# One 8-bit adjacency mask per tile, turned by TensorE in place, in the loading stage of a four-layer graph network

## What was changed

The second, 16-bit form of the mask is gone. VectorE makes one mask per tile, straight into `no_edge`, as the byte 64 where there is no edge: one instruction that compares and multiplies. The byte 64, read as an 8-bit float, is 2.0. TensorE takes those bytes from `no_edge` as the stationary operand of an ordinary matmul against the identity, which writes float32 into four banks of PSUM, and ScalarE scales by half of `NEG`. The copies on ScalarE and the second masks on VectorE fall away, and with them their semaphores: a mask now waits for its tile's load alone. The loops of the stage are unrolled, ScalarE loads its table for the square root ahead of its loop in place of behind it, and the row statistics of x stand between the masks of tiles 13, 14 and 15 in place of behind tile 15. Layer 3 scales the mask by 1/64 more. Layer 2's use of `no_edge` keeps its instruction.

```diff
@@ -42,6 +42,9 @@
 UNIT_DOWN = 0.5 / UNIT_UP ** 2
 TINY = 2.0 ** -40
 LN2 = float(np.log(2.0))
+
+
+MASK_U8 = 64
 
 
 BYTE_BITS = (2.0 ** 6, 2.0 ** 14, 2.0 ** 22, 2.0 ** 29)
@@ -153,26 +156,21 @@
         ab = at(A_F + 14336, [2, D], F32)
         wtmp = at(A_F + 16384, [2 * D], F32)
         adjb = [at(o, [N], I32) for o in (A_UB, A_XB, A_R3 + 8192, A_G)]
-        bb = [at(A_R3 + 4096 * b, [N], BF16) for b in range(2)]
         diag_save = at(A_D, [T, P], U8)
 
         w_ld, x_ld = sem("weights_loaded"), sem("x_loaded")
         adj_ld = [sem(f"adj_loaded{b}") for b in range(4)]
         consts_ok, wmax_ok, wall_ok = sem("consts_ok"), sem("weight_max"), sem("weight_max_all")
-        bb_ok, m_ok, tp_ok, mt_ok = sem("mask_tile"), sem("mask_kept"), sem("mask_turned"), sem("mask_T_kept")
-        wp, m_odd = sem("weight_prep"), sem("mask_kept_odd")
+        m_ok, tp_ok, mt_ok = sem("mask_kept"), sem("mask_turned"), sem("mask_T_kept")
+        wp = sem("weight_prep")
         dg = sem("diagonal")
-        gate, gate_sp = sem("act_gate"), sem("sync_gate")
+        gate = sem("act_gate")
 
         def load_sync(sp):
-            with sp.Fori(0, T // 4) as i:
-                for b in range(4):
-                    sp.wait_ge(bb_ok, i * 4 + b + 1)
-                    sp.sem_inc(gate_sp, 1)
-                    if b % 2 == 1:
-                        sp.wait_ge(m_odd, i * 2 + b // 2 + 1)
-                        sp.sem_inc(gate_sp, 1)
-                    sp.dma_start(adjb[b], adj_t[:, bass.ds(i * 4 + b, 1), :]).then_inc(adj_ld[b], 16)
+            for n in range(T):
+                if n >= 4:
+                    sp.wait_ge(m_ok, n - 3)
+                sp.dma_start(adjb[n % 4], adj_t[:, n:n + 1, :]).then_inc(adj_ld[n % 4], 16)
 
         def load_weights(eng):
             for i, w in enumerate(weights):
@@ -203,31 +201,25 @@
 
         def load_tensor(pe):
             pe.wait_ge(consts_ok, 3)
-            pe.sem_inc(tp_ok, 2)
-            with pe.Fori(0, T // 2) as i:
-                for b in range(2):
-                    pe.wait_ge(bb_ok, i * 2 + b + 5)
-                    pe.wait_ge(mt_ok, i * 2 + b + 1)
-                    for j in range(T):
-                        last = pe.transpose(tp(b, BF16)[:, P * j:P * j + P], bb[b][:, P * j:P * j + P], ident[:])
-                    last.then_inc(tp_ok, 1)
+            for n in range(T):
+                pe.wait_ge(m_ok, n + 1)
+                if n >= 2:
+                    pe.wait_ge(mt_ok, n - 1)
+                rows = no_edge[:, n].bitcast(F8)
+                for j in range(T):
+                    last = pe.matmul(psum[:, 4 * (n % 2) + j // TC, P * (j % TC):P * (j % TC) + P], rows[:, P * j:P * j + P],
+                                     ident[:], start=True, stop=True)
+                last.then_inc(tp_ok, 1)
 
         def load_scalar(act):
             load_weights(act)
-            act.sem_inc(mt_ok, 2)
-            act.sem_inc(m_ok, 1)
-            with act.Fori(0, T // 4) as i:
-                for b in range(4):
-                    if b % 2 == 0:
-                        act.wait_ge(bb_ok, i * 4 + b + 5)
-                        act.sem_inc(gate, 1)
-                        act.activation(no_edge[:, bass.ds(i * 4 + b, 1), :].rearrange("p a j -> p (a j)"), bb[0],
-                                       ACT.Copy).then_inc(m_ok, 1)
-                    act.wait_ge(tp_ok, i * 4 + b + 3)
-                    act.sem_inc(gate, 1)
-                    act.activation(no_edge_T[:, :, bass.ds(i * 512 + b * P, P)],
-                                   tp(b % 2, BF16).rearrange("p (j i) -> p j i", j=T), ACT.Copy, scale=NEG
-                                   ).then_inc(mt_ok, 1)
+            act.wait_ge(consts_ok, 1)
+            sqrt_table(act)
+            for n in range(T):
+                act.wait_ge(tp_ok, n + 1)
+                act.activation(no_edge_T[:, :, P * n:P * n + P],
+                               psum[:, 4 * (n % 2):4 * (n % 2) + 4, :].rearrange("p a (j i) -> p (a j) i", i=P),
+                               ACT.Copy, scale=NEG / 2.0).then_inc(mt_ok, 1)
 
         def load_vector(dve):
             count = [0]
@@ -237,20 +229,11 @@
                 ins.then_inc(wp, 1)
                 dve.wait_ge(wp, count[0])
 
-            dve.sem_inc(bb_ok, 4)
-            dve.sem_inc(m_odd, 2)
-
             def mask_tiles(first, last):
 
                 for n in range(first, last):
-                    i, b = n // 4, n % 4
-                    dve.wait_ge(adj_ld[b], i * 16 + 16)
-                    dve.wait_ge(tp_ok, n + 1)
-                    if b % 2 == 0:
-                        dve.wait_ge(m_ok, i * 2 + b // 2 + 1)
-                    else:
-                        dve.tensor_scalar(no_edge[:, n], adjb[b], 0, None, ALU.is_le).then_inc(m_odd, 1)
-                    dve.tensor_scalar(bb[b % 2], adjb[b], 0, None, ALU.is_le).then_inc(bb_ok, 1)
+                    dve.wait_ge(adj_ld[n % 4], 16 * (n // 4 + 1))
+                    dve.tensor_scalar(no_edge[:, n], adjb[n % 4], 0, MASK_U8, ALU.is_le, ALU.mult).then_inc(m_ok, 1)
             mask_tiles(0, 4)
             dve.wait_ge(w_ld, 16 * 14)
             step(dve.tensor_reduce(wmax[:, 0:7], wraw.rearrange("p w k o -> p w (k o)"), AX_X, ALU.max,
@@ -293,18 +276,22 @@
             split_weights(((W0, ws0), (WNB, ws1[:, :, :, 0:D])))
             mask_tiles(10, 12)
             split_weights(((WLINE, ws1[:, :, :, D:]), (W2, ws2[:, :, :, 0:D])))
-            mask_tiles(12, 14)
+            mask_tiles(12, 13)
             split_weights(((WQ, wsq), (WK, wsk), (WV, wsv)))
             step(dve.tensor_scalar(ws2[:, 0, :, D:], w12[:], wup[:, WS:WS + 1], None, ALU.mult))
             step(dve.scalar_tensor_tensor(ws2[:, 1, :, D:], w12[:], wup[:, WS:WS + 1], ws2[:, 0, :, D:],
                                           ALU.mult, ALU.subtract))
-            mask_tiles(14, 16)
-            dve.wait_ge(bb_ok, T + 4)
+            mask_tiles(13, 14)
+            dve.wait_ge(x_ld, 16)
+            for t in range(T // 2):
+                row_stats(dve, fronts[0], t)
+            mask_tiles(14, 15)
+            for t in range(T // 2, T):
+                row_stats(dve, fronts[0], t)
+            mask_tiles(15, 16)
+            dve.wait_ge(m_ok, T)
             step(dve.memset(G[:, :, 0, D:], 1.0))
             step(dve.memset(G[:, :, 1, D:], 0.0))
-            dve.wait_ge(x_ld, 16)
-            for t in range(T):
-                row_stats(dve, fronts[0], t)
             dve.wait_ge(consts_ok, 6 + 4)
 
         def set_diagonal_aside(dve):
@@ -1584,7 +1571,7 @@
 
         def l3_pool(pool):
             def mask(m, par):
-                nc.gpsimd.tensor_scalar(m3[par], no_edge[:, m], -NEG,
+                nc.gpsimd.tensor_scalar(m3[par], no_edge[:, m], -NEG / MASK_U8,
                                         sc[:, 7:8], ALU.mult, ALU.add).then_inc(m3_ok, 1)
 
             def take(n, k, par):
@@ -1661,7 +1648,7 @@
             return dict(pool=fronts[i].pool, vector=fronts[i].vector, scalar=fronts[i].scalar, tensor=fronts[i].tensor)
 
         stages = [
-            dict(sync=load_sync, pool=load_pool, vector=load_vector, scalar=lambda e: (load_scalar(e), sqrt_table(e)),
+            dict(sync=load_sync, pool=load_pool, vector=load_vector, scalar=load_scalar,
                  tensor=load_tensor),
             front_stage(0),
             dict(pool=l0_unit_pool, vector=l0_unit_vector, scalar=l0_unit_scalar, tensor=l0_unit_tensor),
```

## The program it belongs to

```python
x = x + L0(relu(layernorm(x)), adj)   # cosine similarity, masked softmax, times Wh
x = x + L1(relu(layernorm(x)), adj)   # mean of the first 64 neighbours, two linear maps
x = x + L2(relu(layernorm(x)), adj)   # e = leaky_relu(s1 + s2), masked softmax, times h, elu
x = x + L3(relu(layernorm(x)), adj)   # 8 heads, masked scores, one-hot of the row's maximum, times V
# adj: int32 (2048, 2048), masks are adj > 0 (L0 adds the diagonal)
```

## Where the time went without the edit

| what | before |
|---|---|
| median of 3 runs | 1037.48 us (1037.31 to 1038.48) |
| profiled execution: time, span | 1040.81 us, 1039.0 us |
| busy in the span: PE, DVE, ACT, POOL | 860.0, 797.6, 694.3, 198.2 us |
| busy in the first 75 us: PE, DVE, ACT, POOL | 29.65, 54.29, 50.71, 5.27 us |
| bytes moved in the first 80 us | 20.99 MB |
| first instruction of the stage behind loading (L352) | 73.44 us |

### Profiler output for the unedited kernel

One profiled execution on the slowest core, in us unless ns is written; L12 is line 12 of the kernel. 1 busy time (PEld: TensorE's weight loads), 2 busy tenths in 40 slices (PEclk: granted clock), 3 DMA queues, 4 the chain that ended last, 5 costly groups with the idle time before them and its releaser, 6 DMA issues. The chain is left out here.

```text
span 1039.0 us, 22306 instructions
## 1 busy us (share of the span) xinstructions
PE 860.0 (83%) x8326; PEld 590.1 (57%) x8352; DVE 797.6 (77%) x1448; ACT 694.3 (67%) x882; POOL 198.2 (19%) x303
## 2 busy tenths in 40 slices
PE   2547899999968988446988995957999999999996
PEld 2435666666645756322554553623777677677665
DVE  3987678888844566667997676658999999999991
ACT  3976666667641010334776786526999999999995
POOL 1015000000045892500221001110111211121121
PEclk9858899999989999676998998987999999999999
DMA  9910000000000000000000001694000000000000
GB/s 341 414 52 1 1 1 1 1 0 1 1 11 1 2 1 1 1 1 1 1 1 1 2 1 48 167 265 98 12 13 10 15 15 10 10 21 10 11 22 13
DMA packets 24928, 40.97 MB, mean 39 GB/s; under 512 B 2080, under 2 KB 21792, under 8 KB 22816
## 3 DMA queue, kind: packets, MB, share of 16 engines
q1 hardware_dynamic: 20272, 35.92, 10.9%
q10 hardware_dynamic: 4592, 4.20, 1.2%
HBM read 31.72 MB, written 8.39 MB: 39 GB/s over the span
## 5 line engine op out<-in xcount | busy, mean ns | idle before, releaser
L1559 ACT ACTIVATE arena<-arena,row_min 128x2048 fp8e4<-128x2048 f32 x128 | 258.0, 2016 | 15.5 <-DVE row_min L1535 15.5
L1475 PE MATMUL psum<-arena 128*128 128x512 f16 x512 | 156.7, 393 | 28.7 <-DVE row_min L1535 16.6
L1535 DVE CUSTOM_DVE_ANT_0 arena<-psum,arena 128x1024 f32<-128x1024 f32 x128 | 156.4, 1224 | 21.7 <-ACT arena L1559 10.3
L1535 DVE CUSTOM_DVE_ANT_0 arena<-psum,arena,row_min 128x1024 f32<-128x1024 f32 x128 | 162.5, 1280 | 0.6 <-PE psum L1475 0.6
L1488 PEld LDWEIGHTS psum<-byte_bit,arena 128*128 128x128 fp8e4 x2048 | 124.1, 98 | 44.3 <-issue 24.8
L1488 PE MATMUL psum<-byte_bit,arena 128*128 128x128 bf16 x2048 | 137.0, 220 | 7.6 <-ACT arena L1567 7.5
L619 PE MATMUL psum<-arena 128*128 128x512 f16 (+1 forms) x384 | 92.9, 379 | 1.0 <-POOLq L146 1.0
L380 POOL TENSOR_SCALAR arena<-arena,cols 128x256 f32<-128x256 f32 x56 | 30.3, 559 | 309.0 <-DVE cols L358 309.0
L1498 PEld LDWEIGHTS psum<-arena 128*128 128x128 fp8e4 x2048 | 76.2, 97 | 21.2 <-issue 0.7
L1567 ACT ACTIVATE arena<-psum 128x512 int32<-128x512 f32 x128 | 77.6, 607 | 15.2 <-PE psum L1488 14.4
L1498 PE MATMUL psum<-arena 128*128 128x64 f16 x2048 | 81.1, 193 | 0.6 <-issue 0.6
(11 more groups left out here) (228 smaller groups left out, 1677.7 us busy)
## 6 DMA issues: line engine op xcount, KB each, us to landing
arena<-adj SPq DMA_DIRECT2D x16, 1024.0 KB, 8.1
qk_rows<-arena SPq DMA_DIRECT2D x16, 256.0 KB, 4.2
arena<-qk_rows SPq DMA_DIRECT2D x12, 256.0 KB, 5.7
arena<-qk_rows SPq DMA_DIRECT2D x4, 768.0 KB, 13.5
arena<-x ACTq DMA_DIRECT2D x1, 2048.0 KB, 28.9
x_save<-arena SPq DMA_DIRECT2D x1, 2048.0 KB, 6.9
arena<-qk_rows SPq DMA_DIRECT2D x16, 128.0 KB, 5.8
arena<-x_save SPq DMA_DIRECT2D x16, 128.0 KB, 2.0
```

What stands on the lines that cost most here:

```text
L1475: last = pe.matmul(psum[:, 2 * buf + c, :], q4[:, h, bass.ds(n * P, P)], k4[:, h, HB * q + CH * c:HB * q + CH * c + CH], start=True, stop= ...
L1535: dve.tensor_tensor_reduce(ms[h % 4][:, q], psum[:, 2 * buf:2 * buf + 2, :].rearrange("p a b -> p (a b)"), m3[par][:, HB * q:HB * q + HB], ...
L1559: act.activation(picks[:, h].rearrange("p (a b) -> p a b", a=2), ms[h % 4], ACT.Sign, bias=row_min[:, 1, h:h + 1], scale=-1.0, saturate=Fa ...
```

## A guess before measuring

VectorE was taken to bound the loading stage: weight work from 21.5 us, mask 15 ending near 63.2, then 4.1 us of tail; next stage near 67.6 instead of 73.4 us, later stages unchanged: 1031.5 us, range 1028.5 to 1036.5.

## Timing with the edit

The kernel needs nearly the same time, 0.34% more.

The changed kernel takes 1040.82 us (median of 14 runs, 1038.79 to 1046.97) where the kernel before takes 1037.49 us in the same comparison: a ratio of 1.0034, with a 95% interval of 1.0019 to 1.0049, that is 2.0 to 5.1 us slower. One of the 14 runs of the kernel before took 1512.93 us and is left out of the ratio. The forecast was 1031.5 us.

The account below looks back on a forecast made before the run.

Parts of the forecast that it names:

- a loading stage 6 us shorter: Loading stage: the next stage starts near 67.6 us in place of 73.4 us, about 6 us gained.
- this landing time: Loading stage: last small load issued at 15.13 us, landing 5.5 us later; VectorE's weight work starts at an estimated 21.5 us.
- its removal as free: Start of loading: the first four masks no longer wait for ScalarE (16.42 us before) and fall into idle time.
- The work behind that start: Loading stage behind the weight start: VectorE's 48.6 us of work become 41.7 us, then 4.1 us of turning and eviction.
- the saving of the second masks: Loading stage, VectorE: eight second masks go; six stand behind 24.58 us and cost 1.15 us each back to back.
- the turning and eviction of the last tile: End of loading, behind mask 15: newly on the path, 1.88 us each plus hand-overs, 4.1 us.
- the 67.6 us forecast: End of loading: mask 15 ends near 63.2 us, and the next stage starts near 67.6 us.
- The forecast's way to the other side: Loading-stage masks: VectorE's rate halves, twelve masks at 1.2 us more add 14 us, time 1045 us; slower given 0.06.

## Looking back

### Why the prediction was wrong

The forecast was a loading stage 6 us shorter and 1031.5 us in all. The stage became 2.49 us longer and the kernel 3.5 us slower (ratio 1.0034).

- **Main cause: the weights landed 9 us later than forecast, because the adjacency tiles no longer left the DMA to them.** The forecast let VectorE's work on the weights begin at 21.5 us, from the issue of the last small load in the kernel before (15.13 us) and its 5.5 us to landing, with 0.9 us added for the tiles that would compete. It began at 30.64 us; before the change, at 24.58 us. The step that failed is this landing time: it gave the competition of the tiles 0.9 us and took the issue time of that load as fixed. The load was issued at 24.46 us, 9.33 us later, and took 6.2 us to land, so the competition cost 10.0 us. ScalarE's issues stand behind each other in its program, and beside the tiles some took longer: four loads of 0.1 KB each kept it issuing for 8.33 us where they had taken 2.25 us. What such an issue waits for, the trace does not show.
- **What had kept the DMA free was a wait that looked like a defect.** In the kernel before, the first mask waited until 16.42 us for a semaphore of ScalarE. The forecast counted its removal as free. But a buffer is loaded again only when its mask is done, so that wait kept SyncE's queue empty while the rest of the weights landed: the first tile to use a buffer again was asked for at 17.89 us, where after the change four were asked for between 7.17 and 16.40 us. Between 16 and 20 us ScalarE's queue moved 0.95 MB before the change, and 0.20 MB after it, next to 1.47 MB of tiles. With the tiles from the fifth on held until the weights had landed, and nothing else changed, the weight work began at 20.76 us and the kernel took 1035.7 us in place of 1040.8. With only the old hold of the first mask put back, it began at 20.77 us, and the kernel took 1037.0 us. The order of VectorE's work has a part in the loss as well: tiles 4 to 7 (counted from 0) were all in their buffers by 28 us (SyncE's queue sent nothing from 28 to 32 us), but their masks stand behind the work on the weights in its program and began at 34.55 us. No run made them in the idle time.
- **The work behind that start was forecast well.** The forecast put 46.1 us between the start on the weights and the next stage (41.7 us of VectorE's work, 4.1 us of turning and eviction, 0.3 us to the barrier); it is 75.93 - 30.64 = 45.29 us, and before the change it was 48.86 us. So the saving of the second masks was real, and the turning and eviction of the last tile were in the sum. That tail is a loss against the kernel before, which covered it with the statistics of x: with these back behind the last mask the stage ends 2.88 us sooner, and the kernel took 1038.95 us.
- **The account against the kernel before.** Start on the weights +6.06 us; from there to the next stage -3.57 us, in which the six second masks (about -6.9 us) and the bare tail (3.61 us of wait at the barrier in place of 0.21 us) stand against each other; sum +2.49 us. The interval of the whole, 2.0 to 5.1 us, holds it. Whether another microsecond is lost behind the stage stays open. The profiled execution does not show that. Layer 2 took 219.9 us in it against 216.5 us, with the granted clock of TensorE at 0.50 (1.2 GHz) from 605 to 615 us, where before the change it was at 0.50 from 565 to 575 us. But the same code of layer 2 took 214.8 us with the statistics put back and 219.9 us with the tiles held back, so this differs between executions and is not shown to be the change's.
- **The gain of 6 us was not to be had by protecting the weights alone, either.** From 20 to 50 us the DMA ran at 407 to 427 GB/s before the change, with a busy share of 1.02 to 1.06: it was full. With the weights first, VectorE then waited 5.69 us for three tiles, and the stage ended at 71.70 us in place of the 67.6 us forecast. With the statistics of x behind the last mask besides, which covers the bare tail, it ended at 68.92 us and the kernel took 1032.7 us (ratio to the kernel before 0.9926 to 1.0003). With the tiles held back and x moved behind tile 4, that tile's mask came 3.7 us sooner than with the tiles held back alone, but x was late by 3.10 us and the end was 72.99 us. The forecast's sum had no term for the bytes: it took tiles, weights and x all to be there when VectorE wanted them.
- **The forecast's way to the other side did not happen.** It was that a mask which compares and multiplies takes twice as long. It takes 1221 ns; one that only compares, to bytes as well, took 1222 ns. ScalarE's eviction of float32 takes 1874 ns, that of bf16 took 1872 ns. The slower time came by a way that the forecast did not name as one.

### What to carry to other kernels

Before a wait at the start of a kernel is taken away, look at what it keeps out of the DMA queues: here a mask that came 10.5 us sooner pulled the next tiles into the queues and pushed the landing of the weights, which all of VectorE's later work needs, from 20.6 to 30.6 us. Where two queues are loaded at the same time, reckon the share of each by bytes per packet (here 7.1 KB against 1.0 KB), and try to let the reloads of the wide tiles wait for the narrow loads that come first; here that brought the weight work 9.9 us forward, of which 4.2 us reached the end of the stage. Here work that needs no other engine was worth more behind the last hand-over than ahead of it: the statistics of x covered 3 us of turning and eviction.

### What the runs showed of the hardware

In the changed kernel the two DMA queues, while both had packets to send, sent them one for one: 208 and 208 in the 4 us from 16 us, and within 2 packets of each other in the 4 us before and behind these, while the bytes stood 1.47 to 0.20 MB. In the kernel with x behind the tiles the same holds from 44 to 52 us (404 and 406 packets, 2.94 and 0.42 MB). The Trainium skill, page "DMA: Bandwidth & Descriptors", section "Queues, rings and completion order", states that each DMA engine goes round its queues and takes a whole packet from one before it turns to the next; the counts above fit that, if what the profile counts as a packet is what the page calls one.

A load that has been issued does not at once get its share. Before the change the first tile to use a buffer again was issued at 17.89 us, and SyncE's queue sent its first packet only after 22.0 us, while ScalarE's queue was sending x. With the tiles held back until the weights had landed it was issued at 20.75 us and began after 24.0 us; with x moved out of its way, issued at 19.61 us, it began before 21.0 us. Why a load waits behind one that another engine issued is not shown.

Loads in the queues also hold up the engine that issues: ScalarE's two loads of `attn` and four of `we` took 5.39 and 8.33 us to issue beside the tiles, and 2.02 and 2.14 us with the tiles held back, and ScalarE's first eviction started only at 27.06 us (17.20 us with the tiles held back). In the kernel before they took 5.70 and 2.25 us, the first beside the first four tiles.
